# Expert results scaled by a coefficient carried in the row, and added to their tokens' rows in DRAM by accumulating indirect transfers

## What was changed

A row in `xg_dram` becomes 274 f32 words wide: 256 words for the token's two f16 parts, 16 for its coefficients (zero for an expert that it did not choose), 2 for its token number. Pad rows hold zeros and a token number behind the last token. VectorE picks a tile's coefficient column (`coefficient`), scales the result by it on its way out of PSUM (`result_out`), and GpSimd adds the 128 rows to `acc_dram` by an accumulating indirect transfer (`add_up`). Tiles of even and odd number have an accumulator each, and an add waits for the add two tiles earlier. The accumulators of both layers are zeroed by SyncE ahead of the first expert loop. After the last add they are loaded as a whole and added to `x_res` in two halves. SyncE stores no results any more and may load up to eight tiles ahead. Weight loads beyond the fourth are issued by ScalarE, `slots` and `tables` come one step earlier, and the memsets for the attention are spread over the expert loop.

```diff
+XR = D + NE + 2
...
-        xg_dram = nc.dram_tensor("xg_dram", (NE * CAP, 2 * D), F16).ap()
-        y_dram = [nc.dram_tensor(f"y_dram{f}", (NX * P, D), F32).ap() for f in range(2)]
+        xg_dram = nc.dram_tensor("xg_dram", (NE * CAP + P, XR), F32).ap()
+        pad_dram = nc.dram_tensor("pad_dram", (P, XR), F32).ap()
+        acc_dram = [[nc.dram_tensor(f"acc_dram{f}{a}", (T + P, D), F32).ap() for a in range(2)] for f in range(2)]
...
-        x_hl = R1[:, 2048:4096].bitcast(F16).rearrange("p (t a d) -> p t a d", t=TT, a=2)
-        xg = R1[:, 2048:4096].bitcast(F16).rearrange("p (s n) -> p s n", s=8)
+        row_f = R1[:, 2048:2048 + TT * XR].rearrange("p (t n) -> p t n", t=TT)
+        row_i = R1[:, 2048:2048 + TT * XR].bitcast(I32).rearrange("p (t n) -> p t n", t=TT)
+        row_h = R1[:, 2048:2048 + TT * XR].bitcast(F16).rearrange("p (t n) -> p t n", t=TT)
+        x_hl = row_h[:, :, 0:2 * D].rearrange("p t (a d) -> p t a d", a=2)
+        cf = row_f[:, :, D:D + NE]
+        token = row_i[:, :, D + NE:XR]
...
+        def adds_up_to(n):
+
+            return 16 * (n // 2 + 1)
...
                 if n >= 8:
                     sp.wait_ge(s_xgp, n - 7)
-                r = sp.value_load(tab_r[0:1, s:s + 1], min_val=0, max_val=NE * CAP - P)
-                sp.dma_start(xg[:, n % 8, :], xg_dram[bass.ds(r, P), :]).then_inc(s_xg[n % 8], 16)
+                    sp.wait_ge(s_add[n % 2], adds_up_to(n - 8))
+                r = sp.value_load(tab_r[0:1, s:s + 1], min_val=0, max_val=NE * CAP)
+                sp.dma_start(row_f[:, n % 8, :], xg_dram[bass.ds(r, P), :]).then_inc(s_xg[n % 8], 16)
 
             def fill_pads(f):
 
 
                 sp.wait_ge(s_tab, f + 1)
+                sp.wait_ge(s_pad_rows, 32)
                 for e in range(NE):
                     r = sp.value_load(tab_p[0:1, e:e + 1], min_val=0, max_val=NE * CAP - P)
-                    sp.dma_start(xg_dram[bass.ds(r, P), :],
-                                 x_hl[:, 0].rearrange("p a d -> p (a d)")).then_inc(s_pad, 16)
-
-            def store_result(f, s):
-                n = f * NX + s
-                sp.wait_ge(s_ysb[n % 2], n // 2 + 1)
-                sp.dma_start(y_dram[f][s * P:(s + 1) * P, :], y_sb[:, n % 4, :]).then_inc(s_yst[n % 4], 16)
-
-            def experts(f):
-                for s in range(4):
-                    load_tokens(f, s)
-                for s in range(NX):
-                    if s + 4 < NX:
-                        load_tokens(f, s + 4)
-                    store_result(f, s)
+                    sp.dma_start(xg_dram[bass.ds(r, P), :], pad_dram).then_inc(s_pad, 16)
+
+            def load_sums(f):
+                for n in (f * NX + NX - 2, f * NX + NX - 1):
+                    sp.wait_ge(s_add[n % 2], adds_up_to(n))
+                for h in range(2):
+                    for a in range(2):
+                        rows = acc_dram[f][a][h * CH:(h + 1) * CH, :].rearrange("(t p) d -> p t d", p=P)
+                        sp.dma_start(acc[:, a, h * TPC:(h + 1) * TPC, :], rows).then_inc(s_acc[h], 16)
...
-            for j in range(NST, len(jobs)):
-                load_job(j)
+            sp.wait_ge(s_pad_src, 2)
+            sp.dma_start(pad_dram, pad_f).then_inc(s_pad_rows, 16)
+            sp.dma_start(xg_dram[NE * CAP:NE * CAP + P, :], pad_f).then_inc(s_pad_rows, 16)
             fill_pads(0)
-            experts(0)
-            fill_pads(1)
-            experts(1)
+            for f in range(2):
+                for a in range(2):
+                    sp.dma_start(acc_dram[f][a].rearrange("(t p) d -> p t d", p=P),
+                                 zeros.unsqueeze(1).to_broadcast([P, TT + 1, D])).then_inc(s_zero, 16)
             ov = out.rearrange("(t p) d -> p t d", p=P)
-            for t in range(TT):
-                sp.wait_ge(s_comb, NK + TOPK * (t + 1))
-                sp.dma_start(ov[:, t, :], x_res[:, t, :]).then_inc(s_out, 16)
-            sp.wait_ge(s_out, 16 * TT)
+            for f in range(2):
+                if f:
+                    fill_pads(f)
+                for s in range(NX):
+                    load_tokens(f, s)
+                load_sums(f)
+            for h in range(2):
+                half = slice(h * TPC, (h + 1) * TPC)
+                sp.wait_ge(s_comb, 2 + h + 1)
+                sp.dma_start(ov[:, half, :], x_res[:, half, :]).then_inc(s_out, 16)
+            sp.wait_ge(s_out, 32)
...
+            def attention_tiles(s):
+                if s == 14:
+                    pool.wait_ge(s_wlo, len(jobs))
+                    nc.gpsimd.memset(kT[:, 0:NKV // 2, :].rearrange("p g n -> p (g n)").bitcast(F32), 0.0)
+                elif s == 18:
+                    nc.gpsimd.memset(kT[:, NKV // 2:NKV, :].rearrange("p g n -> p (g n)").bitcast(F32), 0.0)
+                elif s == 22:
+                    nc.gpsimd.memset(kaug[:], 0.0)
+                    nc.gpsimd.memset(vals[:], 0.0).then_inc(s_pool, 1)
+                elif s == 26:
+                    pool.wait_ge(s_pool, 2)
+                    nc.gpsimd.memset(kaug[:, :, :, 24:26], 1.0)
+                    nc.gpsimd.memset(vals[:, :, :, HD:HD + 1], 1.0).then_inc(s_ready, 1)
+
+            def token_numbers():
+                nc.gpsimd.iota(token, pattern=[[P, TT], [0, XR - D - NE]], base=0,
+                               channel_multiplier=1).then_inc(s_token, 1)
...
-                            x_hl[:, t].rearrange("p a d -> p (a d)"), None).then_inc(s_scat, 16)
-
-            def gather(f):
-                pool.wait_ge(s_y_row, f + 1)
-                for i in range(4):
-                    last = max(n for n in range((f + 1) * NX) if n % 4 == i)
-                    pool.wait_ge(s_yst[i], 16 * (last // 4 + 1))
-                for j in range(NK):
-                    if j >= 8:
-                        pool.wait_ge(s_comb, f * NK + j - 7)
-                    nc.gpsimd.indirect_dma_start(
-                        y_got[:, j % 8, :], None, y_dram[f],
-                        bass.IndirectOffsetOnAxis(ap=y_row[:, j // TOPK, j % TOPK:j % TOPK + 1], axis=0)
-                    ).then_inc(s_got[j % 8], 16)
+                            row_f[:, t, :], None).then_inc(s_scat, 16)
+
+            def add_up(f, s):
+                n = f * NX + s
+                pool.wait_ge(s_ysb, n + 1)
+                if s == 0 and f == 0:
+                    pool.wait_ge(s_zero, 64)
+                if n >= 2:
+                    pool.wait_ge(s_add[n % 2], adds_up_to(n - 2))
+                nc.gpsimd.indirect_dma_start(
+                    acc_dram[f][n % 2], bass.IndirectOffsetOnAxis(ap=row_i[:, n % 8, D + NE:D + NE + 1], axis=0),
+                    y_sb[:, n % 4, :], None, compute_op=ALU.add).then_inc(s_add[n % 2], 16)
 
             constants()
+            token_numbers()
             low_parts(0)
             scatter(0)
-            attention_tiles()
-            gather(0)
+            for s in range(NX):
+                add_up(0, s)
+                attention_tiles(s)
+            pool.wait_ge(s_comb, 2)
             nc.gpsimd.memset(qaug[:, :, :, 24:32], 0.0).then_inc(s_ready, 1)
             low_parts(1)
             for t in range(TT):
@@ -584,8 +618,10 @@
                 nc.gpsimd.tensor_tensor(x_res[:, t, :], x_res[:, t, :], bias[:, QKV:QKV + D],
                                         ALU.add).then_inc(s_xb, 1)
             low_parts(2)
+            token_numbers()
             scatter(1)
-            gather(1)
+            for s in range(NX):
+                add_up(1, s)
...
+                if j >= 1 and j + NST - 1 < len(jobs):
+                    act.wait_ge(s_wlo, j)
+                    load_job(act, j + NST - 1)
...
-            def result_out(n):
-                act.wait_ge(s_ye, n + 1)
-                if n >= 4:
-                    act.wait_ge(s_yst[n % 4], 16 * (n // 4))
-                nc.scalar.activation(y_sb[:, n % 4, :], y_bank[n % 2][:, 0:D], ACT.Copy).then_inc(s_ysb[n % 2], 1)
...
+                nc.vector.scalar_tensor_tensor(out=cf, in0=sel[:, 0:TT, :], scalar=0.5 / WS, in1=pr[:, :, 0:NE],
+                                               op0=ALU.mult, op1=ALU.mult)
+                link(nc.vector.tensor_scalar(rden[:, :, 1], rden[:, :, 1], 0.5 / WS, None, ALU.mult))
...
+            def coefficient(f, s):
+
+                n = f * NX + s
+                dve.wait_ge(s_xg[n % 8], 16 * (n // 8 + 1))
+                nc.vector.scalar_tensor_tensor(out=coef_of[:], in0=row_f[:, n % 8, D:D + NE], scalar=1.0,
+                                               in1=whose[:, s, :], op0=ALU.mult, op1=ALU.mult,
+                                               accum_out=coef[:, n % 4:n % 4 + 1]).then_inc(s_coef, 1)
+
             def result_out(n):
                 dve.wait_ge(s_ye, n + 1)
+                dve.wait_ge(s_coef, n + 1)
                 if n >= 4:
-                    dve.wait_ge(s_yst[n % 4], 16 * (n // 4))
```

(148 more changed lines are left out.)

15 lines of the change are left out of this document (5 added, 10 removed).

## The program it belongs to

```python
def ffn(x):                      # 1024 x 256
    shared = silu_and_mul(x @ shared_gate_up_w.T) @ shared_down_w.T * sigmoid(x @ sgate_w.T)
    topk_w, topk_ids = top_k(softmax(x @ gate_w.T), 4)         # 16 experts, 4 for each token
    acc = 0
    for e in range(16):                                        # hidden width of an expert: 176
        coef = sum(where(topk_ids == e, topk_w, 0.0), axis=-1)
        acc += (silu_and_mul(x @ w13[e].T) @ w2[e].T) * coef[:, None]
    return shared + acc

x = x + 0.5 * ffn(layernorm(x))
x = x + attention(layernorm(x))  # 32 heads of width 8, 8 key-value heads, causal, rotary
x = x + 0.5 * ffn(layernorm(x))
```

## Baseline

| | before |
|---|---|
| median of 3 runs | 940.23 us (937.84 to 940.90) |
| the profiled execution: its time, its span | 935.53 us, 933.7 us |
| PE, DVE, ACT, POOL busy | 654.0, 499.9, 412.1, 174.3 us |
| mean granted TensorE clock, share of full speed | 0.868 |
| chain that ended last: PE, issue, DMA, DVE | 48%, 14%, 13%, 10% |
| indirect gathers: count, mean time on GpSimd | 64, 952 ns |

### One profiled run, no edit

One profiled execution on the slowest core, in us unless ns is written; L12 is line 12 of the kernel. 1 busy time (PEld: TensorE's weight loads), 2 busy tenths in 40 slices (PEclk: granted clock), 3 DMA queues, 4 the chain that ended last, 5 costly groups with the idle time before them and its releaser, 6 DMA issues.

```text
span 933.7 us, 14578 instructions
## 1 busy us (share of the span) xinstructions
PE 654.0 (70%) x4452; PEld 331.2 (35%) x4452; DVE 499.9 (54%) x1320; ACT 412.1 (44%) x777; POOL 174.3 (19%) x179
## 2 busy tenths in 40 slices
PE   5684467776770067899999999987739776777700
PEld 3342234443440033333333444534415443444400
DVE  7997122222233598789997787537605332322323
ACT  6474233333340065664656677776104343433300
POOL 1686000000006751200000000001750000000066
PEclk9886698889895579999999999998869999989955
DMA  5687222222213300000000000000332222222134
GB/s 156 194 276 218 79 70 70 73 69 69 68 63 93 98 1 1 1 1 1 1 1 1 1 1 1 1 1 1 119 113 69 77 72 69 74 78 76 58 113 119
DMA packets 48841, 61.73 MB, mean 66 GB/s; under 512 B 6528, under 2 KB 40704, under 8 KB 48768
## 3 DMA queue, kind: packets, MB, share of 16 engines
q1 hardware_dynamic: 42624, 44.01, 15.2%
q0 software_dynamic: 6144, 16.79, 5.8%
HBM read 34.82 MB, written 25.95 MB: 65 GB/s over the span
## 4 chain that ended last, share of the span: by engine, by line
PE 48%; issue 14%; DMA 13%; DVE 10%; SPq 6%; ACT 5%; POOL 4%; POOLq 0%; DVEq 0%; ACTq 0%
PE psum L1099 14%; DMA R<-xg_dram 10%; PE psum L1329 7%; PE psum L1313 6%; PE psum L1302 6%; POOL qTs L556 4%; PE psum L1147 2%; SPq L457 2%; PE psum L1300 2%; DVE R L949 2%; DMA kT<-w_dram 2%; SPq L472 1%; PE psum L1316 1%; PE psum L1191 1%; DVE m_part L1049 1%
## 5 line engine op out<-in xcount | busy, mean ns | idle before, releaser
L1049 DVE TENSOR_REDUCE m_part<-psum 128x1 f32<-128x512 f32 (+3 forms) x384 | 187.9, 550 | 41.7 <-PE psum L1302 39.4
L729 ACT ACTIVATE R<-psum 128x1024 f32<-128x1024 f32 x144 | 141.5, 1024 | 67.7 <-PE psum L1313 45.4
L931 DVE SCALAR_TENSOR_TENSOR R<-psum,R 128x176 f32<-128x176 f32 x94 | 32.1, 342 | 206.2 <-ACT R L656 205.4
L556 POOL DMA_INDIRECT qTs<-y_dram,y_row x64 | 60.9, 952 | 403.9 <-DMA y_dram<-R 385.0
L1099 PE MATMUL psum<-W_ex,R 128*128 x564 | 115.0, 345 | 22.8 <-issue 21.4
L649 ACT ACTIVATE R<-psum 128x512 f16<-128x512 f16 x94 | 55.9, 596 | 121.9 <-PE psum L1147 121.5
L1302 PE MATMUL psum<-kT,qTs 128*128 128x512 f16 (+3 forms) x384 | 104.8, 332 | 1.0 <-DVE m_part L1049 0.6
L1147 PE MATMUL psum<-ident,R 128*128 128x128 f16 x376 | 40.6, 237 | 81.9 <-DMA R<-xg_dram 81.8
L1313 PE MATMUL psum<-qTs,kT 128*128 128x512 f16 x288 | 89.3, 380 | 3.0 <-ACT qTs L722 2.6
L544 POOL DMA_INDIRECT xg_dram<-R,o_tok x64 | 75.3, 1177 | 51.9 <-DVE o_tok L852 33.0
L1099 PE MATMUL psum<-xT,W_sh 128*128 128x512 f16 x264 | 69.6, 415 | 21.9 <-issue 13.7
(11 more groups left out here) (163 smaller groups left out, 970.4 us busy)
## 6 DMA issues: line engine op xcount, KB each, us to landing
R<-xg_dram SPq DMA_DIRECT2D x94, 128.0 KB, 2.0
y_dram<-R SPq DMA_DIRECT2D x94, 128.0 KB, 1.7
kT<-w_dram SPq DMA_DIRECT2D x15, 512.0 KB
xg_dram<-R SPq DMA_DIRECT2D x32, 128.0 KB
kT<-w_dram SPq DMA_DIRECT2D x6, 384.0 KB
kT<-w_dram SPq DMA_DIRECT2D x8, 192.0 KB
x_res<-x_dram SPq DMA_DIRECT2D x8, 128.0 KB, 2.3
xg_dram<-R,o_tok POOLq DMA_INDIRECT x64
```

What stands on the lines that cost most here:

```text
L556: nc.gpsimd.indirect_dma_start(y_got[:, j % 8, :], None, y_dram[f], bass.IndirectOffsetOnAxis(ap=y_row[:, j // TOPK, j % TOPK:j % TOPK + 1 ...
L729: nc.scalar.activation(prob[:, n % 2, 2 * pair:2 * pair + 2, :].rearrange("p g n -> p (g n)"), psum[:, 1024 * pair:1024 * (pair + 1)], ACT ...
L1049: nc.vector.tensor_reduce(m_part[:, h, kc:kc + 1], ps[:, 0:n], axis=AX.X, op=ALU.max).then_inc(free_of(e), 1)
```

## Forecast, written ahead of the run

The prediction took the 94-tile loop to be bound by SyncE's program order, loads standing behind stores of older results. From 940 us it took 47 (loops), 23 and 20 (tails), added 5 (zeroing): 855 us, range 825 to 905.

## Measured

Change in run time: -14.0%.

| | before | after |
|---|---|---|
| median | 940.57 us (937.84 to 942.54, 4 runs) | 807.70 us (805.58 to 814.39, 4 runs) |
| ratio to before | | 0.8601, 95% interval 0.8547 to 0.8656 |
| span of the profiled execution | 933.7 us | 803.7 us |
| PE, DVE, ACT, POOL busy | 654.0, 499.9, 412.1, 174.3 us | 629.7, 507.6, 399.2, 250.8 us |
| mean granted TensorE clock | 0.868 | 0.894 |

The kernel is 132.9 us faster. To see where, I cut both spans at the same six events: in each layer the first transpose of a token tile and the last result that leaves PSUM, and between the layers the first and last reduction of the attention's score maxima (`m_part`). All times are starts of instructions, in us.

What follows compares the result with a forecast made beforehand.

Steps and rivals of the forecast that it cites:

- ring of result copy, store, load and flight: Token-tile loops, 94 tiles: SyncE's program order, not an engine, was said to bound them, one round per two tiles, every 7.0 us.
- I take 3.1 us a tile: Both expert loops after the change: 0.5 us less on each of 94 tiles, minus 47 us.
- 2.65 us of TensorE work a tile: Expert loops: TensorE's work per tile against 3.6 us a tile before, claimed as a next limit, plus some issue gaps.
- The adds: Expert loops: two in flight, about 1 us on GpSimd and 3.5 to 4.5 us until landed, limiting tiles to 2.3-2.8 us.
- Tails: Behind the last store, 47 us become about 24, minus 23 us; behind the first layer, before a layer norm, minus 20 us.
- Zeroing: Ahead of the first token load: writing 4.7 MB takes some 23 us, mostly hidden by earlier slots and tables, plus 5 us.
- The way to the other side: Expert loops: adds landing after about 8 us give 4.6 us a tile, about 990 us in total; slower had chance 0.08.

## Review

### Why the prediction was wrong in size and right in its mechanism

The change was forecast to make the kernel faster by 85 us, to 855 us with a range from 825 to 905; it was faster by 133 us, 807.7 us. The main cause of the gain is that SyncE's row loads no longer wait behind the stores of late results. Loading rows seven tiles ahead instead of four in the kernel before, with stores and gathers kept, gave 811.4 us, 0.8726 of the time before, where the whole change gave 0.8601. Making each load of the changed kernel wait again for the result five tiles older brought it back to 901.7 us, in one run. The size was missed because a tile took 2.60 us and not the 3.1 us of the forecast.

Point by point:

- **The loops are bound by a ring of result copy, store, load and flight.** Right: a load's issue stood behind the store of an older result, which waited for VectorE's copy out of PSUM (in other rounds ScalarE's). With the wait put back into the changed kernel, the chain again came round every 7.0 us for two tiles, with a flight (a load's time to landing) of 2.1 us, and a tile took 3.63 us. With loads seven tiles ahead in the kernel before, a tile took 2.36 us although every store was still there.
- **"I take 3.1 us a tile", which gives minus 47 us.** This is the step that failed. A tile took 2.60 us after the change and 3.70 before, so the loops lost 103.8 us, 57 us more than forecast. The forecast began from 2.65 us of TensorE work a tile, read as busy time over tiles in a stretch of the stalled loop, and put issue gaps on top. That busy time was itself stretched by the stalls: behind a wait for rows the four transposes took 0.40 us instead of 0.33, and the first six expert products 1.07 instead of 0.90, sometimes 1.94. With loads seven ahead, 893 and 896 matmuls made 109.9 and 107.8 us of busy time at granted clocks of 0.97 and 1.00, where the stalled loops had 129.8 and 125.0 us at 0.88 and 0.93. A tile's work was 2.3 us with hardly a gap. The stretch behind the forecast also gave 3.6 us a tile before the change; that was right for the second loop (3.62), but the first took 3.78, and the mean was 3.70. Both errors went the same way.
- **The adds: about 1 us on GpSimd, 3.5 to 4.5 us to land, 2.3 to 2.8 us a tile.** The GpSimd time was 1.56 us, not 1, but the whole of an add, from its start until it landed, was 3.5 to 5.4 us where the chain shows it, against the forecast's 4.5 to 5.5, its two times added. The adds did become the next limit for part of the loop: with plain writes in their place, which leave a token only its last result, the two loops took 15.2 us less together, and the kernel 0.8369 of the time before.
- **Tails: minus 23 us behind the last tile and minus 20 behind the first layer's.** Nearly right: minus 26.4 us to the end of the kernel and minus 23.7 us to the attention's first score maximum. Here the new data flow earns its keep, since the kernel with only its loads moved kept tails of 69.0 and 48.3 us, against 45.3 and 20.8.
- **Zeroing: plus 5 us.** Too small. The first tile came 18.7 us later, and that of the second layer 4.6 us later. With the zeroing moved out of the start the first tile came 7.5 us earlier; filling the pads from SBUF as well brought it to 9.8 us earlier; the remaining 8.9 us are open, and so are the 4.6 us. The forecast charged the zeros as a queue ahead of the first row load, but the chain shows them beside the last weight loads, which took up to 10.1 us each at a DMA share of 1.01 and about 340 GB/s.
- **The way to the other side**, an add that lands after 8 us, did not come about: none in the chain took more than 5.43 us.

In sum the forecast was short by 57 us in the loops and 7 in the tails, and too cheap by 18 us at the two starts, which makes the 45 us between its 85 and the 130 us of the traces.

The price of TensorE's work is thus to be read with care. Here is the chain of the kernel before behind one wait for rows (four transposes, a gap, six products), and then both of its loops (bounds and length, busy time and count of TensorE's matmuls, its weight loads, VectorE, ScalarE and GpSimd, granted clock, DMA share, GB/s):

```profile
735.36 0.40 PE psum L1147 x4
735.75 0.46 issue
736.21 1.07 PE psum L1099 x6
```

```profile
103.00:281.00 178.00, 129.75 (x893) 74.93 (x893) 52.48 (x165) 66.85 (x165) 0.00 (x0) 0.88 0.22 69
716.00:887.00 171.00, 125.00 (x897) 71.82 (x894) 54.34 (x171) 65.61 (x165) 0.00 (x0) 0.93 0.22 69
```

TensorE's busy time is not a fixed amount of work in this case: 897 matmuls gave 125.0 us of it in the stalled second loop, and 896 gave 107.8 us in the one with loads seven ahead. The Trainium skill says, in "Perfetto Trace Analysis", section "Tensor Engine Instruction (MATMUL, LD_WEIGHTS)", that the end of a product in the trace is estimated and not observed. No run here can tell an estimated end from an observed one.

On the start, the Trainium skill's "DMA: Bandwidth & Descriptors", section "Issuing engines are not separate DMA queues", says that transfers begun by different engines run on the same 16 DMA engines and interleave. The trace agrees: weight loads issued by ScalarE and zeros issued by SyncE filled the engines together, and taking the zeros away moved the first tile from 121.9 to 114.4 us.

What the whole change adds to loading seven tiles ahead is then: 51 us less in the tails, 22 us more in the loops (244.1 against 221.8 us, of which 15.2 us go with plain writes), and 23 us more at the two starts. That leaves a gain of about 6 us between the two traces (spans of 803.7 and 809.4 us). The ratios, 0.8601 (95% interval 0.8547 to 0.8656) against 0.8726 (0.8671 to 0.8781), put the whole change ahead by about one part in a hundred, and the medians, 807.70 and 811.44 us, by half of that; each ratio goes by its own measurement of the kernel before (940.57 and 932.7 us), and the two kernels were not measured side by side.

### What to carry to other kernels

When loads and stores share an engine's program, look at what stands in front of each load: a load behind the store of a late result makes a ring, and its cure may be one number, to be tried before a new data flow. When a stall is to be removed, don't take the price of an engine's work from the stalled stretch; take it from a place in the chain where the engine ran two or three rounds without a wait, or from a cheap variant in which the stall is gone. Zeroing that seems to be off the path can take time from the transfers beside it, 7.5 us up to the first tile here, so try it where the transfer engines are idle.

### What the runs showed of the hardware

- An accumulating indirect transfer of 128 rows of 1 KB kept GpSimd 1.56 us, a plain one of the same rows 0.97 us. From the start of the instruction to the landing the chain has 3.5 to 5.4 us with the add, and 2.4 to 2.7 us without it but for two of 4.1 and 3.7 us.
- Right behind a wait for rows of 2 to 4 us, TensorE's six gate and up products took 1.07 us, sometimes 1.94 us, instead of 0.90 us, with a granted clock of 0.88 and 0.93 over the stalled loops and 0.97 and 1.00 over the free ones.
- 16 pad fills of 137 KB, issued beside scatters and weight loads, took 44.35 us from DRAM and 39.26 us from SBUF, 2.8 and 2.5 us each. Between 46 and 71 us TensorE waited 1.1 to 2.6 us before each product with no releaser shown; the cause was not isolated. The 16 fills of the kernel before, 128 KB each and behind the weight loads, took some 17 us, 1.09 us each.
